# A fused attention and mixture layer: attention product one step later, feed-forward pieces of a batch spread over two batches

### Which function is being tuned?

```python
q = (layernorm(x) @ Wq), k = (ctx @ Wk), v = (ctx @ Wv)          # 16 heads of 64
attn = softmax(q @ k.T / 8, axis=-1)
x = x + tanh(g_xattn) * ((attn @ v) @ Wo + bo)

xn = layernorm(layernorm(x)) * ln_gamma + ln_beta
logits = (xn / |xn| * scale) @ (mu / |mu|)                       # tokens x (experts, slots)
dispatch = softmax(logits, axis=experts)
combine = softmax(logits, axis=all slots)
slot_in = dispatch.T @ xn                                        # (experts, slots) x width
h = gelu(slot_in @ w1 + b1)
slot_out = h @ w2 + b2
x = x + tanh(g_ffn) * (combine @ slot_out)
```

### Which lines change?

TensorE issues `attend(i - 1)` at the head of step i, ahead of `score(i + 1)`, where it issued `attend(i)` at the end of step i. The output projection stands between the two transposes of probabilities. `xT`, `transpose_xn2`, `logits` and `slot_inputs` stand behind the attention work of a step, one of them in each step of a batch; the transposes of the dispatch and combine weights of a batch come in the first two steps of the next but one batch and its slot product in the fourth. Layer norm of the next batch starts earlier (`norm1_stats(b + 2)` and `norm1(b + 2)`), with an own load for the second batch. `x1_stats` is cut in two. The high and low parts of `xn2` have two buffers. The transposes of xn2 use `misc_a` and the dispatch transposes `misc_b`, with the waits that follow from it. The programs of ScalarE, VectorE and GpSimd are ordered to match.

```diff
-        xn2_h = sb(top, "xn2_h", [P, NT, D], F32R)
-        xn2_l = sb(top, "xn2_l", [P, NT, D], F32R)
+        xn2_h = sb(top, "xn2_h", [P, 2, NT, D], F32R)
+        xn2_l = sb(top, "xn2_l", [P, 2, NT, D], F32R)
...
-            sp.dma_start(x_all[:, 1:B, :, :], x[1:B, :, :].rearrange("b (t p) d -> p b t d", p=P)).then_inc(x_loaded, 16)
+            sp.dma_start(x_all[:, 1, :, :], rows(x[1, :, :], P)).then_inc(x1_loaded, 16)
+            sp.dma_start(x_all[:, 2:B, :, :], x[2:B, :, :].rearrange("b (t p) d -> p b t d", p=P)).then_inc(x_loaded, 16)
...
+                wait(pool, slotin_done, b - 1)
+                nc.gpsimd.tensor_tensor(xn2_l[:, b % 2, :, :], xn2[:, :, :], xn2_h[:, b % 2, :, :].bitcast(F32),
...
+            for i in range(-1, ND + 1):
...
+                if i < ND - 1:
+                    normalise(i + 1, 0)
+                    normalise(i + 1, 1)
...
+                if b >= 1 and d == 1:
+                    xn2_low(b - 1)
+                if 0 <= b and d == 2:
                     residual_bias(b)
...
+                if b >= 1 and d == 3:
+                    disp_norm(b - 1)
+                    comb_norm(b - 1)
...
-                copy(xn2T_h[:, :, :].rearrange("p c n -> p (c n)"), misc_b[:, :]).then_inc(xn2Th_ready, 1)
+                copy(xn2T_h[:, :, :].rearrange("p c n -> p (c n)"), misc_a[:, :]).then_inc(xn2Th_ready, 1)
...
-                copy(disp_h[:, :, :].rearrange("p t e -> p (t e)"), misc_a[:, :]).then_inc(disph_ready, 1)
+                copy(disp_h[:, :, :].rearrange("p t e -> p (t e)"), misc_b[:, :]).then_inc(disph_ready, 1)
...
+                if b >= 3 and d == 0:
+                    slot_in_copy(b - 3)
                 if b >= 1 and d == 1:
                     guess2(b - 1)
+                if b >= 1 and d == 2:
+                    guess3(b - 1)
+                if b < B - 2 and d == 3:
+                    guess1(b + 2)
                 if i >= 1:
                     attn_high(i - 1)
-                if b >= 1 and d == 2:
-                    guess3(b - 1)
-                if b >= 1 and d == 3:
-                    comb_exp(b - 1)
-                    disp_exp(b - 1)
-                if b >= 2 and d == 0:
-                    slot_in_copy(b - 2)
-                if 0 <= b < B - 1 and d == 0:
-                    guess1(b + 1)
-                if 0 <= b < B - 1 and d == 1:
-                    xT_high(b + 1)
                 if 0 <= i < ND:
                     probT_copy(i, 0)
                 if i < ND - 1:
                     exps(i + 1, 0)
-                if b >= 1 and d == 2:
-                    logits_scaled(b - 1)
-                if i < ND - 1:
                     exps(i + 1, 1)
                 if 0 <= i < ND:
                     probT_copy(i, 1)
...
+                if 0 <= b < B - 1 and d == 0:
+                    xT_high(b + 1)
                 if b >= 1 and d == 1:
+                    xn2T_high(b - 1)
                     square_sums(b - 1)
+                if b >= 1 and d == 2:
+                    logits_scaled(b - 1)
+                if b >= 1 and d == 3:
+                    comb_exp(b - 1)
+                    disp_exp(b - 1)
                 if k_chunk(i) is not None:
                     k_copy(k_chunk(i))
                 if v_chunk(i) is not None:
                     v_copy(v_chunk(i))
-                if b >= 1 and d == 1:
-                    xn2T_high(b - 1)
-                if b >= 1 and d == 3:
-                    disp_high(b - 1)
-                    combT_high(b - 1)
+                if b >= 2 and d == 0:
+                    disp_high(b - 2)
+                if b >= 2 and d == 1:
+                    combT_high(b - 2)
...
             guess2(B - 1)
+            slot_in_copy(B - 2)
+            combT_high(B - 2)
             square_sums(B - 1)
...
-            def x1_stats(b):
+            def x1_add(b):
 
                 dve.wait_ge(y_done, DUOS * (b + 1))
                 dve.wait_ge(xb_ready, b + 1)
                 dve.wait_ge(tanh_ready, 1)
                 xb = x_all[:, b, :, :].rearrange("p t d -> p (t d)")
                 V.scalar_tensor_tensor(xb, y_ps[:, :], tanhs[:, 0:1], xb, ALU.mult, ALU.add).then_inc(x1_ready, 1)
+
+            def x1_stats(b):
                 dve.wait_ge(x1_ready, b + 1)
                 hold()
                 moments(b, stats2, mv2, ffn_chain, FFN * b + 1)
...
-                wait(dve, slotin_done, b)
-                V.tensor_copy(xn2_h[:, :, :], xn2[:, :, :]).then_inc(xn2h_ready, 1)
+                wait(dve, slotin_done, b - 1)
+                V.tensor_copy(xn2_h[:, b % 2, :, :], xn2[:, :, :]).then_inc(xn2h_ready, 1)
...
-                split(xn2T_l[:, :, :].rearrange("p c n -> p (c n)"), misc_b[:, :],
+                split(xn2T_l[:, :, :].rearrange("p c n -> p (c n)"), misc_a[:, :],
...
-                split(disp_l[:, :, :].rearrange("p t e -> p (t e)"), misc_a[:, :],
+                split(disp_l[:, :, :].rearrange("p t e -> p (t e)"), misc_b[:, :],
...
+            norm1_stats(1, x1_loaded)
...
                 if b >= 1 and d == 1:
-                    x1_gamma(b - 1)
                     x1_hat(b - 1)
-                if 0 <= b < B - 1 and d == 1:
-                    xT_low(b + 1)
+                if b >= 2 and d == 2:
+                    combT_low(b - 2)
                 if b >= 1 and d == 2:
                     token_scale(b - 1)
                 if b >= 1 and d == 3:
-                    comb_reciprocal(b - 1)
-                    disp_reciprocal(b - 1)
-                if 0 <= b < B - 1 and d == 0:
-                    norm1_stats(b + 1, x_loaded)
-                if i < ND - 1:
-                    reciprocals(i + 1, 0)
+                    comb_max(b - 1)
+                    disp_max(b - 1)
                 if i < ND - 2:
                     q_copy(i + 2)
                 if i < ND - 1:
+                    reciprocals(i + 1, 0)
+                if b < B - 2 and d == 3:
+                    norm1(b + 2)
+                if b >= 2 and d == 1:
+                    disp_low(b - 2)
+                if b >= 1 and d == 0:
+                    x1_add(b - 1)
+                if i < ND - 1:
                     reciprocals(i + 1, 1)
-                if 0 <= b < B - 1 and d == 0:
-                    norm1(b + 1)
                 if b >= 1 and d == 0:
                     x1_stats(b - 1)
+                if 0 <= b < B - 1 and d == 0:
+                    xT_low(b + 1)
+                if b >= 1 and d == 0:
+                    x1_gamma(b - 1)
                 if b >= 1 and d == 1:
                     xn2_high(b - 1)
                     guard_norm(b - 1)
                     xn2T_low(b - 1)
-                if b >= 1 and d == 2:
-                    comb_max(b - 1)
-                    disp_max(b - 1)
+                if 0 <= b < B - 2 and d == 2:
+                    norm1_stats(b + 2, x_loaded)
                 if b >= 1 and d == 3:
-                    disp_low(b - 1)
-                    combT_low(b - 1)
+                    disp_reciprocal(b - 1)
+                    comb_reciprocal(b - 1)
...
-            x1_gamma(B - 1)
+            disp_low(B - 2)
             x1_hat(B - 1)
+            xn2_high(B - 1)
+            combT_low(B - 2)
             guard_norm(B - 1)
             xn2T_low(B - 1)
             token_scale(B - 1)
-            xn2_high(B - 1)
...
-                wait(pe, slotin_ready, b - 2)
+                wait(pe, slotin_ready, b - 3)
...
-                wait(pe, combTl_ready, b)
+                pe.wait_ge(xTl_ready, min(b + 3, B))
+                wait(pe, slotin_ready, b - 1 if b < B - 1 else b)
                 for t in range(NT):
                     for c in range(DC):
-                        last = nc.tensor.transpose(misc_b[:, c * N + t * P:c * N + (t + 1) * P],
+                        last = nc.tensor.transpose(misc_a[:, c * N + t * P:c * N + (t + 1) * P],
...
-                pe.wait_ge(xTl_ready, min(b + 3, B))
...
+                wait(pe, combTl_ready, b)
...
-                        last = nc.tensor.transpose(misc_a[:, t * ES + c * P:t * ES + (c + 1) * P],
+                        last = nc.tensor.transpose(misc_b[:, t * ES + c * P:t * ES + (c + 1) * P],
...
+                pe.wait_ge(displ_ready, b + 1)
...
+                pe.wait_ge(logit_ready, min(b + 2, B - 1))
...
                 b, d = divmod(i, DUOS)
+                if i >= 1:
+                    attend(i - 1)
                 if i < ND - 1:
                     score(i + 1)
-                if b >= 2 and d == 0:
-                    slot_inputs(b - 2)
-                if 0 <= b < B - 1 and d == 1:
-                    xT(b + 1)
-                if b >= 1 and d == 2:
-                    logits(b - 1)
                 if 0 <= i < ND:
                     transpose_prob(i, 0)
                 if i < ND - 2:
                     project_q(i + 2)
                 if i == -1:
                     transpose_ctx(1)
+                if i >= 1:
+                    output_projection(i - 1)
```

(47 more changed lines are left out.)

### What did one profiled run look like?

The page is one execution under the profiler, slowest core; times in us unless marked ns, Lnnn a source line. Parts: engine busy times, 40 slices in busy tenths (PEclk is TensorE's granted clock), DMA queues, the critical chain, the costliest instruction groups (busy, mean ns, idle before and its releaser), DMA issues. The chain is left out here.

```text
span 382.6 us, 7324 instructions
## 1 busy us (share of the span) xinstructions
PE 319.7 (84%) x2573; PEld 269.4 (70%) x2573; DVE 210.4 (55%) x520; ACT 234.1 (61%) x880; POOL 115.4 (30%) x116
## 2 busy tenths in 40 slices
PE   1486998889988998899889979997999858459986
PEld 0355886778866887788678868876878737349885
DVE  1224646784477457754775586458546833430565
ACT  3327775669655965696569656876687673335131
POOL 3025543235123422351236114611462352120000
PEclk9999999999998999999999999999999998657999
DMA  6940000000000000000000000000000640000024
GB/s 176 362 130 2 1 2 1 2 3 0 2 1 2 3 0 3 0 2 2 1 3 2 1 2 0 2 3 1 2 2 1 140 83 0 3 1 0 2 83 138
DMA packets 9989, 11.07 MB, mean 29 GB/s; under 512 B 704, under 2 KB 9088, under 8 KB 9952
## 3 DMA queue, kind: packets, MB, share of 16 engines
q1 hardware_dynamic: 9185, 9.68, 9.0%
q10 hardware_dynamic: 560, 0.53, 0.4%
q0 software_dynamic: 208, 0.40, 0.3%
HBM read 8.51 MB, written 2.10 MB: 28 GB/s over the span
## 5 line engine op out<-in xcount | busy, mean ns | idle before, releaser
L258 POOL TENSOR_TENSOR prob<-prob,prob_rec 128x480 f32<-128x480 f32 x64 | 64.3, 1010 | 177.8 <-DVE prob_rec L631 177.4
L377 ACT ACTIVATE prob<-scores_ps,neg_max 128x120 f32<-128x120 f32 x256 | 88.5, 379 | 9.1 <-DVE neg_max L620 9.0
L377 ACT ACTIVATION_READ_ACCUMULATOR prob<-scores_ps,neg_max 128x1 f32 x256 | 58.1, 227 | 0.0
L903 PE MATMUL probT_ps<-ident,prob 128*120 128x128 f32 x256 | 39.7, 278 | 16.2 <-ACT probT L338 15.8
L338 ACT ACTIVATE probT<-probT_ps 120x512 f32<-120x512 f32 x64 | 39.6, 619 | 18.7 <-PE probT_ps L903 18.7
L631 DVE RECIPROCAL prob_rec<-prob_sum 128x4 f32<-128x4 f32 x64 | 11.2, 175 | 67.5 <-ACT prob L377 67.5
L903 PEld LDWEIGHTS probT_ps<-ident,prob 128*120 128x120 f32 x256 | 28.0, 137 | 21.6 <-issue 19.9
L892 PEld LDWEIGHTS scores_ps<-k_t,q_t 64*128 64x128 f32 x512 | 31.7, 191 | 13.5 <-issue 13.4
L828 PE MATMUL proj_ps<-xT_h,wq_h 128*128 128x256 f32 x128 | 39.4, 307 | 0.8 <-ACT k_t L338 0.8
L620 DVE TENSOR_REDUCE neg_max<-scores_ps 128x8 f32<-128x960 f32 x32 | 36.7, 1148 | 5.5 <-PE scores_ps L892 5.5
L828 PE MATMUL y_ps<-wo_h,attn_h 128*128 128x256 f32 x128 | 39.3, 307 | 0.0
(11 more groups left out here) (150 smaller groups left out, 728.7 us busy)
## 6 DMA issues: line engine op xcount, KB each, us to landing
out_dram<-out_t SPq DMA_DIRECT2D x8, 256.0 KB, 2.1
x_all<-in_x_dram SPq DMA_DIRECT2D x1, 1792.0 KB, 16.3
slot_in<-in_L_xattn_Wo_dram SPq DMA_DIRECT2D x1, 1024.0 KB, 17.9
w_t<-in_L_ffn_w_dram SPq DMA_DIRECT2D x1, 1024.0 KB
slot_in<-in_L_xattn_Wq_dram ACTq DMA_DIRECT2D x1, 512.0 KB, 11.8
wk<-in_L_xattn_Wk_dram SPq DMA_DIRECT2D x1, 512.0 KB, 8.7
wv<-in_L_xattn_Wv_dram SPq DMA_DIRECT2D x1, 512.0 KB, 11.0
slot_in<-in_L_xattn_Wq_dram SPq DMA_DIRECT2D x1, 512.0 KB, 11.8
```

Of the source, the lines that this page charges most:

```text
L258: nc.gpsimd.tensor_tensor(pr, pr, prob_rec[:, i % 2, u, :, :].unsqueeze(3).broadcast_to([P, 2, NT, M]), ALU.mult).then_inc(prob_ready, 1)
L377: last = nc.scalar.activation(prob[:, i % 2, u, h, t, :], scores_ps[:, h, j:j + M], ACT.Exp, bias=neg_max[:, i % 2, h, u, t:t + 1], accum_ ...
L903: last = nc.tensor.transpose(probT_ps[0:M, o:o + P], prob[:, i % 2, u, h, t, :], ident[:, :])
```

### How fast was the old version?

| what | value |
|---|---|
| median of 3 runs | 384.39 us (383.74 to 386.3) |
| profiled execution | 384.38 us, span in the trace 382.6 us |
| TensorE (PE) busy | 319.7 us, 84% of the span |
| ScalarE (ACT) busy | 234.1 us, 61% |
| VectorE (DVE) busy | 210.4 us, 55% |
| GpSimd (POOL) busy | 115.4 us, 30% |
| scores of one step, 16 matmuls | 1.16 us |
| a copy or split of 512 columns on ScalarE or VectorE | 0.6 to 0.7 us |

### What happened to the run time?

New time over old: 0.9128, so faster.

The changed kernel takes 351.87 us (351.5 to 351.96, 4 runs) beside 385.35 us of the kernel before on the same chip: ratio 0.9128, 95% interval 0.9079 to 0.9176, so 33.5 us or 8.7% less. The prediction had the direction and the stage (the loop), but less than half of the size: 370 us, range 361 to 381.

A forecast was written before the change was run, and what follows sets the result against it. The prediction took TensorE to bound the kernel where the change acts, busy 34.58 of 38.00 us. About 15 us back in the loop and about 1 us more at the ending: 384.4 - 15 + 1 = 370 us, range 361 to 381.

The forecast's parts named there:

- What counts is what now stands between score and product: Loop: ready work, the output projection of some 1.5 us, between the probability transposes fills TensorE's wait; moving attend only renames.
- the 11.0 us that TensorE waited for the probability copy: Between the two probability transposes, 40 to 300 us: wait for the probT copy, counted as removable by the output projection.
- the two smaller waits: Loop, 40 to 300 us: xn2 transposes 5.8 us, key projection for query copy 3.6 us, removable by earlier x1_gamma and copy.
- So about 3.4 us in 38 can be won: Loop, 182 to 220 us: TensorE bounds, busy 34.58 of 38.00 us, leaving about 3.4 us to win.
- TensorE's own work is 91% of that, 8.5 us: Loop step: of 9.3 us on average, TensorE's own work takes 91%, 8.5 us.
- Of some 20 us I expect about 15 back; the rest turns into short waits: Loop: about 15 us saved of some 20 us of TensorE waits; VectorE's chores run close to their consumers.
- the 20.4 us of waits: Loop, 40 to 300 us: TensorE's waits for probT copy, xn2 and query copy, 20.4 us of 260, called removable.
- The softmax cycle as the new limit: Loop step: attend, score, maxima, exponentials, copy, attend takes about 7.5 us; may be the new limit but should seldom bind.
- The slower outcome: Each batch: shared PSUM bank stalls TensorE 1 us or more, 8 us lost, 392 us; slower by over 1% 0.08.
- The end, "about 1 us" longer: Ending: the seventh batch's slot product and copies, ahead of the eighth's transposes, add about 1 us.

### Why was the prediction wrong in size?

**The main cause.** VectorE's and ScalarE's own order of work for the layer norms held the softmax up, and with it TensorE. At the end of the first step of each batch VectorE ran the next batch's norm, the residual sum and its moments in one piece, from 183.09 to 187.00 us, with the maxima of the new scores behind it; ScalarE waited 2.83 us for the result and held the attention copy back. With the norms alone brought forward, and TensorE's program untouched, the kernel took 360.27 us beside 383.5 (ratio 0.9374, 0.9322 to 0.9426), 24.0 of the 33.5 us that the full change saves. With the norm of the next batch's tokens alone moved it took 365.66 beside 384.19 (ratio 0.9562), 16.8 us less. Moving only ScalarE's small step, the one that waited 2.83 us, out of the way gave 382.47 beside 384.19 (ratio 0.9951, 0.9911 to 0.999), and at full clock 1.1 us a batch against 3.0 with the norms forward: VectorE held most of it, ScalarE passed it on.

**"What counts is what now stands between score and product": wrong.** The prediction gave the 11.0 us that TensorE waited for the probability copy to the place of the output projection. With this move alone the kernel took 384.67 us beside 383.5 (ratio 1.0016): the wait fell to 0.2 us, other waits grew by about what it had shown (the norm's by 1.4, the query copy's by 4.7, two without a named releaser by 5.4), and the longest step stayed at 10.93 us. With the norms forward, by contrast, TensorE waited 9.8 us for that copy, now in another step, and the kernel was 6% faster. The reasons given for the two smaller waits (for xn2, that x1_gamma, an early piece of its norm, comes a step sooner; for the query copy, that it stands ahead of the softmax's reciprocals) fare no better: the wait for xn2 fell from 5.8 to 0.8 us in the kernel with the first norm alone, where x1_gamma had not moved, and the wait for the query copy was nearly gone (0.9 us once) in the one with both norms, where the query copy had not. The row named the last event before TensorE went on, not what had made that event late; the idle rows of ScalarE (2.83 us for VectorE's moments) would have led one step further back. With the norms forward the projection's move is worth some 3 us (360.14 to 357.22).

**"So about 3.4 us in 38 can be won", "TensorE's own work is 91% of that, 8.5 us": wrong, and this bounded the sum.** By it the whole loop of 281.5 us could give 25 us at most. But a batch went from 37.31 to 32.80 us, 4.5 us less, and a step now takes 32.80 / 4 = 8.20 us. Busy time had been taken as work. A matmul of 256 columns has a record of 282 ns, and in a dense run the next one starts 118 ns after it:

```profile
186.65 0.28 PE L828 MATMUL proj_ps<-xT_l,wq_h 128*128 128x256 f32 x1
186.77 0.28 PE L828 MATMUL proj_ps<-xT_h,wq_l 128*128 128x256 f32 x1
```

So each stop leaves 0.16 us of the last record in the busy time, which back-to-back work hides. Between 182 and 220 us TensorE's matmul time rose from 34.58 to 37.93, by 10%, and its weight loads from 28.80 to 32.97, by 14%; the batches came 37.31 / 32.80 = 1.14 times as fast. The Trainium skill says this in "Perfetto Trace Analysis", under Identifying the Most-Contended Engine: matmul busy time is no good measure of how near TensorE is to its limit; the arithmetic done against the peak, and the weight loads' busy share, are. The trace agrees as to the weight loads, by the 10%, 14% and 14% above.

**"Of some 20 us I expect about 15 back; the rest turns into short waits": wrong.** More came back than the 20.4 us of waits it started from. Between the first and the last attention product the loop fell from 281.50 to 249.12 us, 32.4 less. With the norms forward it took 260.36 us (21.1 less, of which some 1.6 is a stretch at lower clock that only the trace before has), with the slot product's copy moved as well 260.44, with the output projection moved too 256.77 (3.7 less), and with the whole change 249.12 (7.6 less). This last part holds all that is left of the change: the feed-forward pieces spread over the steps and over two batches, the attention product at the head, the second buffers. It was not taken apart in runs of its own. The traces show it in the fourth step: 8.89 us with a 0.9 us wait for the dispatch weights when their transposes stayed in it, 8.32 us with none when the slot product stood there and the transposes a batch later.

**The softmax cycle as the new limit, about 7.5 us: it seldom binds, as the prediction said.** The shortest steady step is 7.72 us, and waits of the attention product for the probability copy come to 1.3 us between 40 and 300 us, all before 100 us. From 140 to 265 us no wait of TensorE is recorded, and in the batch from 156.78 to 189.58 us no two of its matmuls start more than 0.66 us apart (one of 512 columns takes 0.43). Its own work, 8.20 us a step, is the limit there.

**The slower outcome, 392 us through one PSUM bank in strict turn: did not come.** The only recorded wait of a token transpose for that bank is 0.2 us, once, behind the loop.

**The end, "about 1 us" longer: mis-sized.** From the last attention product to the first expert product it went from 25.27 to 29.49 us. The seventh batch's dispatch weights now pass through transpose, two copies and slot product there, and the eighth batch's transposes come behind them: from the start of the last high-part product of the output projection to these transposes it is 7.91 us where it was 4.97 (289.26 to 297.17, 323.16 to 328.13), the 12 matmuls of the slot product among them 213 ns apart at the lower clock. And the shared bank puts the last comb transpose, 1.09 us, on the path between the split of the dispatch weights and the last slot product. The chain of waits of the kernel after at this place:

```profile
309.38 0.70 DVE disp_l L566
310.08 0.14 issue
310.22 1.09 PE misc_b L984 x4
311.30 2.53 PE misc_a L838 x12
```

### What carries over to other kernels?

When the limiting engine waits for a copy, follow the wait back before moving its work: look at what the releasing engine was idle for, and at what its releaser was doing then. A long piece of VectorE work that nobody needs for a step should not stand directly ahead of the maxima that start the softmax; here the place of the first norm was worth some 17 us, and a move on TensorE, made first, nothing. For the floor of a TensorE stage, add up start-to-start distances of back-to-back groups, not matmul busy time. The weight loads' busy share follows the speed, but does not reach 100% at the limit: it was 32.97 of 38 us, 87%, in a stretch without a recorded wait. And look at the clock of each batch before a small difference is put down to an edit: 3.4 us at the lower clock took back what an edit had gained.

### What did the runs show of the hardware that was not expected?

The 32 matmuls that open the expert stage took 5.97 us before and 3.68 after. The granted clock tells why. By windows, of the kernel before and of the kernel after:

```profile
338.00:345.00 7.00, 5.36 (x22) 4.41 (x23) 1.55 (x3) 2.24 (x5) 1.35 (x2) 0.50 0.00 1
345.00:353.00 8.00, 8.00 (x55) 8.00 (x54) 0.00 (x0) 3.90 (x12) 0.00 (x0) 0.73 0.00 0
```

```profile
307.00:315.00 8.00, 5.12 (x24) 4.53 (x25) 1.55 (x3) 2.47 (x6) 1.49 (x2) 0.59 0.00 1
315.00:323.00 8.00, 8.00 (x74) 7.83 (x72) 0.10 (x1) 5.69 (x17) 0.00 (x0) 1.00 0.01 2
```

Behind a stretch in which TensorE was idle for 1.64 of 7 us before the change and for 2.88 of 8 us after it, at or near 0.5 of the full clock (1.2 GHz), the full clock of 2.4 GHz was there when the experts started in the changed kernel (1.00), and only within the next 8 us before (0.73). This gave 2.3 us, which no part of the change aimed at. TensorE's denser ending is not needed for it: in the kernel with the norms forward and the slot product's copy moved, whose TensorE program is that of the kernel before, the same matmuls took 3.68 us too:

```profile
321.60 3.68 PE L1057 MATMUL scores_ps<-slot_in,w_t 128*64 128x128 f32 x32 [0.78 <-ACT slot_in L339]
```

The other five kernels took 5.50 to 6.05 us. In the one with 3.68 the clock fell again later (0.62 from 336 to 345 us), and its experts and outputs took 37.9 us, as before the change. So the 2.3 us depend on when the clock rises and falls; what sets that moment is not shown.

In the loop the clock fell too. In the kernel before TensorE was busy 1.51 of the 3 us from 114 us at a clock of 1.00, then the clock was 0.57 from 117 to 121 us, and that batch took 1.6 us longer. None of the four traces with a norm forward shows this in its loop, nor does that of the full change; whether the missing waits are the reason was not tested.
